# Patch matmuls moved into the setup, a re-ordered drain and fill, experts in twos, and values for four heads at a time

## The diff under test

The patch stage is gone. Its 16 blocks of matmuls stand in PE's instructions of the setup, between the steps of the setup's chain, and DVE's token writes likewise; the first loads are issued by ACT at the start. The zeroing of the expert buffer and the load of `wd` come after the fourth block. In the token stage, probabilities times values are issued for four heads at once, key tile outside and head inside. In the last pairs the scatters of pair 30 are issued within the body of pair 32, and the end of attention of the last pair is mixed with the routing of the one before. In the expert stage two experts share the PE array, by column halves (gate, up) and by row halves (down); the turn of the next four experts stands between gate/up and down, loads have four buffers, and tanh with two DVE steps becomes Silu with one. In the last stage's fill, `rstd` calls stand between gathers.

```diff
@@ setup_phase
         @block.scalar
         def _(act):
+            act.dma_start(wtok[:, :, :], d["wtok"]).then_inc(wl, 16)
+            for n in range(2):
+                act.dma_start(pat[n][:, :, :], d["xpat"][n]).then_inc(loaded[n], 16)
...
+            act.wait_ge(mm[1], 2)
+            act.dma_start(m.wd[:, :, :, :], d["wd"]).then_inc(wdl, 16)
+            for n in range(SLOTS1 // 2048):
+                act.dma_start(d["buf1"][2048 * n:2048 * n + 2048, :].rearrange("(p a) c -> p (a c)", p=128),
+                              zrow[:, :]).then_inc(zs, 16)
...
+        BLOCK_AFTER = {0: 10, 2: 11, 4: 12, 6: 13, 7: 14}
...
+            def patches(i):
+                n = i % 2
+                pe.wait_ge(loaded[n], 16 * (i // 2) + 16)
+                if i >= 2:
+                    pe.wait_ge(tok_ready[n], i // 2)
+                for k in range(KCH):
+                    last = T.matmul(tps[n][:, :], lhsT=wtok[:, k, :], rhs=pat[n][:, k, :],
+                                    start=(k == 0), stop=(k == KCH - 1))
+                last.then_inc(mm[n], 1)
+
+            pe.wait_ge(wl, 16)
+            patches(0)
+            patches(1)
             pe.wait_ge(ld, 16 * len(loads))
...
+            patches(2)
             pe.wait_ge(bv_ready, 1)
...
                 last.then_inc(power_mm, 1)
+                if k in BLOCK_AFTER:
+                    patches(BLOCK_AFTER[k])
...
+            patches(15)
             pe.wait_ge(hk, 32)
@@ token_phase
                 if ahead:
                     patches(r + 2)
+                if not front:
+                    send_rows(r - 2, xf2[p], sli2[p], scattered[p], range(TILES))
                 if back:
                     rstd2(r - 1)
+                if not front:
+                    send_rows(r - 2, xf2[p], sli2[p], scattered[p], range(TILES, 2 * TILES))
...
-                for hh in (2 * e, 2 * e + 1):
-                    for kt in range(2):
-                        n = ROWS - kt
+                for kt in range(2):
+                    n = ROWS - kt
+                    for hh in range(4):
                         last = T.matmul(xb[32 * hh:32 * hh + 32, 0:HALF],
...
+                    if h == 0 and back:
+                        weighted_values(q, 3, vx2[1 - p])
+                    if h in (2, 4, 6):
+                        weighted_values(r, h // 2 - 1, vx2[p])
                     turned(r, h)
-                    if h > 0:
-                        weighted_values(r, h - 1, vx2[p])
-                    elif back:
-                        weighted_values(q, 7, vx2[1 - p])
@@ expert_phase, TensorE
+            def gate_up(r):
+                for q in two:
+                    pe.wait_ge((xa_ready, xd_ready)[q], r + 1)
+                    if r >= 1:
+                        pe.wait_ge(h_ready, 2 * r + q - 1)
+                    for k in two:
+                        for x in two:
+                            last = T.matmul(gps[q][EH * x:EH * x + EH, k, :],
+                                            lhsT=w13[r % BUFS][:, 2 * q + x, EH * k:EH * k + EH], rhs=xT[q][:, x, :],
+                                            start=True, stop=True, tile_position=(0, EH * x))
+                    last.then_inc(gu_mm, 1)
...
+            turn(0)
+            for r in range(N):
+                gate_up(r)
+                if r + 1 < N:
+                    turn(r + 1)
+                down(r)
@@ layer_phase, GpSimd
-            for f in (1, 2):
-                indices(f, f % 2)
-                for n in range(NK):
-                    gather(f % 2, n)
-            rstd(1)
-            passes(pool, body)
+            indices(1, 1)
+            for n in range(NK):
+                gather(1, n)
+            indices(2, 0)
+            for n in range(NK):
+                if n == 3:
+                    rstd(1)
+                gather(0, n)
+            first_body()
+            passes(pool, body, 2)
```

More of the change, by code:

```diff
@@ L160, in setup_phase @@
 def setup_phase(nc, m, d, ctx):
[L164 to L169, removed]
     with ExitStack() as own:
@@ L178, in sem @@
             return sems[-1]
+        NT = GB * NPATCH // 2
         ps = [own.enter_context(nc.psum_tensor(f"setup_ps{n}", [128, 512], F32)) for n in range(4)]
+        tps = [own.enter_context(nc.psum_tensor(f"tok_ps{n}", [128, NT], F32)) for n in range(2)]
+        wtok = sb("wtok", [128, KCH, 128]); pat = [sb(f"patches{n}", [128, KCH, NT]) for n in range(2)]
         emb = sb("emb", [VOCAB, 128]); cw = sb("cw", [128, 2])
@@ L200, in setup_phase @@
         exp_done = sem("step_size_ready")
+        wl, wdl = sem("wtok_loaded"), sem("wd_loaded")
+        loaded, mm = [sem(f"patches_loaded{n}") for n in range(2)], [sem(f"patches_mm{n}") for n in range(2)]
+        tok_ready = [sem(f"tokens_ready{n}") for n in range(2)]
         scale_mm, bias_mm, bv_mm, bo_mm = sem("scale_mm"), sem("bias_mm"), sem("bv_mm"), sem("bo_mm")
@@ L230, in _ @@
                 sp.dma_start(dst, src, allow_slow_non_contiguous=True).then_inc(ld, 16)
[L231 to L248, removed]
+            for i in range(2, 2 * GROUPS):
+                sp.wait_ge(mm[i % 2], i // 2)
+                sp.dma_start(pat[i % 2][:, :, :], d["xpat"][i]).then_inc(loaded[i % 2], 16)
         @block.gpsimd
@@ L254, in _ @@
         def _(act):
+            act.dma_start(wtok[:, :, :], d["wtok"]).then_inc(wl, 16)
+            for n in range(2):
+                act.dma_start(pat[n][:, :, :], d["xpat"][n]).then_inc(loaded[n], 16)
             act.wait_ge(ld, 16 * len(loads))
             nc.scalar.activation(zc[:, 0:1], ls[:, :], ACT.Exp).then_inc(exp_done, 1)
+            act.wait_ge(zz, 1)
+            act.wait_ge(mm[1], 2)
[3 more added lines that the diff above has]
+                              zrow[:, :]).then_inc(zs, 16)
+            act.dma_start(d["y1"][SLOTS1:SLOTS1 + 128, :], zrow[:, 0:128]).then_inc(zs, 16)
+            act.dma_start(d["kpad"][0:1, 0:SEQ], zrow[0:1, 0:SEQ]).then_inc(kst, 16)
+            act.wait_ge(kern_ready, 1)
+            act.dma_start(d["kpad"][0:1, SEQ:SEQ + SEQP], krow[:, :]).then_inc(kst, 16)
+            act.wait_ge(kst, 32)
+            for a in range(2):
+                src = bass.AP(tensor=d["kpad"].tensor, offset=ROWS * (1 - a), ap=[[1, ROWS], [1, SEQP]])
+                act.dma_start(hank[:, a, :], src).then_inc(hk, 16)
+            act.wait_ge(zs, 16 * (SLOTS1 // 2048 + 1))
+            act.wait_ge(wdl, 16)
+        BLOCK_AFTER = {0: 10, 2: 11, 4: 12, 6: 13, 7: 14}
         doublings = []
@@ L318, in _, with tokens @@
             step = Steps(dve, own_step)
+            pos = m.posT[:, None, 1:1 + NPATCH].broadcast_to([128, GB // 2, NPATCH])
+            def tokens(i):
+                n = i % 2
+                dve.wait_ge(mm[n], i // 2 + 1)
+                V.scalar_tensor_tensor(
+                    out=m.tok[:, NT * i:NT * i + NT].rearrange("p (b t) -> p b t", b=GB // 2),
+                    in0=tps[n][:, :].rearrange("p (b t) -> p b t", b=GB // 2),
+                    scalar=m.tokb[:, 0:1], in1=pos, op0=ALU.add, op1=ALU.mult).then_inc(tok_ready[n], 1)
             dve.wait_ge(ld, 16 * len(loads))
+            tokens(0)
+            tokens(1)
             dve.wait_ge(scale_mm, 1)
@@ L472, in setup_phase @@
     nc.all_engine_barrier()
[L475 to L525, removed]
 def token_phase(nc, m, d, ctx):
@@ L670, in rstd2, with send_rows @@
                 nc.gpsimd.tensor_tensor(rs2[:, :], vv2[:, :], nhalf[:, :], ALU.pow).then_inc(rs2_ready, 1)
-            def send_rows(s, xf, sli, scattered):
+            def send_rows(s, xf, sli, scattered, part=range(2 * TILES)):
                 pool.wait_ge(slot_ready, s + 1)
                 pool.nop(nofuse=True)
-                for n in range(2 * TILES):
+                for n in part:
                     nc.gpsimd.indirect_dma_start(
@@ L801, in weighted_values, with heads_back @@
                                         start=(kt == 0), stop=(kt == 1))
-                if e == 1:
-                    last.then_inc(pv_mm, 1)
-            def heads_back(q, osb):
+                last.then_inc(pv_mm, 1)
+            def heads_back(q, osb, pb):
                 pe.wait_ge(o_ready, 4 * q + 4)
@@ L937, in _ @@
             last = PAIRS
-            weighted_values(last, 7, vx2[last % 2])
+            weighted_values(last, 3, vx2[last % 2])
             normed2(last - 1, xf2[(last - 1) % 2])
+            heads_back(last, osb2[last % 2], at)
             router(last - 1)
+            heads_normed(last, at)
             gate_up(last - 1)
             shared_out(last - 1)
+            attention_out(last, at)
             positions(last - 1)
@@ L945, in _ @@
             pe.wait_ge(pos_read, last)
-            heads_back(last, osb2[last % 2])
-            heads_normed(last)
-            attention_out(last)
             normed2(last, xf2[last % 2])
@@ L1302, in _ @@
             passes(dve, body)
-            routed(PAIRS - 1)
-            step = Steps(dve, own_b, STEPS_B * PAIRS)
```

(145 more changed lines are left out.)

131 lines of the change are left out of this document (56 added, 75 removed).

## The computation

```python
h = _L0_tok_ref(x, ...)           # tokens = patches(64, 64, 2352) @ W.T + b, times pos_embed
h = jnp.concatenate([h, _L0_txt_ref(x_txt, ...)], axis=1)   # quantized embedding, causal conv of 2, relu
h = h + _L0_attn_ref(_layernorm(h), ...)   # 8 heads; logits q.k * d**-0.5 - pscale * |qp - kp|**2; softmax; @ v; @ wo
h = h + _L0_ffn_ref(_layernorm(h), ...)    # 64 experts of hidden 64, capacity 256, top 2, and a shared expert
h = h + _L1_attn_ref(_layernorm(h), ...)   # norm, state-space layer over time, gelu, gated output
h = h + _L1_ffn_ref(_layernorm(h), ...)    # 8 experts of hidden 256, top 2

# _L0_ffn_ref, the routed part
buf = jnp.zeros((E, CAP, d)).at[flat_e, pos].set(x_pairs, mode='drop')
h = jax.nn.silu(jnp.einsum('ecd,edh->ech', buf, w1)) * jnp.einsum('ecd,edh->ech', buf, w3)
y = jnp.einsum('ech,ehd->ecd', h, w2)
y_pairs = jnp.where(valid, y[flat_e, jnp.minimum(pos, CAP - 1)], 0.0)
```

## Where the time went without the edit

| | us |
|---|---|
| time, median of 3 runs | 2951.18 (2950.0 to 2953.58) |
| profiled execution's own time | 2948.1 |
| its span | 2945.8 |
| PE busy | 2657.6 (90%) |
| DVE busy | 1858.8 (63%) |
| POOL busy | 1603.7 (54%) |
| ACT busy | 1304.2 (44%) |
| matmuls of the patches, L511 | 135.3 in 608 records |
| probabilities times values, L798 | 226.6 in 2048 records |
| scatters of routed rows, L676 | 563.4 in 256, 2.201 each |
| gathers of expert rows, L1572 | 566.0 in 256, 2.211 each |

### Profiler output for the unedited kernel

How to read it: one execution, slowest core, us unless ns; L and a number is a source line. 1 busy time by engine, 2 the same in 40 slices (tenths; PEclk the granted TensorE clock), 3 DMA queues, 4 the chain that set the end, 5 groups by cost and what they waited for, 6 DMA issues and landing times. The chain is left out here.

```text
span 2945.8 us, 46619 instructions
## 1 busy us (share of the span) xinstructions
PE 2657.6 (90%) x14510; PEld 1720.4 (58%) x14510; DVE 1858.8 (63%) x5343; ACT 1304.2 (44%) x3076; POOL 1603.7 (54%) x1004
## 2 busy tenths in 40 slices
PE   2796999999999999999947728999999999999998
PEld 2684566666666666666625515555555555555565
DVE  4001156666666666666643347888888888888862
ACT  0001467777777777777614413333333333333332
POOL 0001025555555555555560088777777777777721
PEclk9996599999999999999958958999999999999999
DMA  6471000000000000000006512222222222222210
GB/s 237 150 283 50 3 8 17 16 16 15 14 13 12 11 10 9 8 8 6 5 5 189 155 21 61 65 64 63 63 67 64 64 61 61 61 61 61 61 50 30
DMA packets 191473, 163.12 MB, mean 55 GB/s; under 512 B 114486, under 2 KB 178823, under 8 KB 183866
## 3 DMA queue, kind: packets, MB, share of 16 engines
q1 hardware_dynamic: 60090, 130.94, 12.6%
q0 software_dynamic: 114688, 23.11, 5.6%
q10 hardware_dynamic: 16640, 8.39, 0.9%
HBM read 128.46 MB, written 36.28 MB: 56 GB/s over the span
## 5 line engine op out<-in xcount | busy, mean ns | idle before, releaser
L676 POOL DMA_INDIRECT scratch_buf<-xf,slot_i x256 | 563.4, 2201 | 75.3 <-issue 75.3
L1572 POOL DMA_INDIRECT s_gathered<-scratch_y,s_slots x256 | 566.0, 2211 | 54.3 <-issue 51.5
L1779 ACT ACTIVATE s_silu<-s_gate_ps 128x388 f32<-128x388 f32 x512 | 252.3, 493 | 668.0 <-PE s_gate_ps L1680 665.6
L1149 DVE TENSOR_REDUCE minus_maxima<-scores 97x4 f32<-97x772 f32 x256 | 246.1, 961 | 323.7 <-PE scores L770 316.7
L1685 PE MATMUL s_up_ps<-s_x_expert,tok 128*128 128x388 f32 x1024 | 418.7, 491 | 10.8 <-POOL s_x_expert L1581 10.8
L1680 PE MATMUL s_gate_ps<-s_xgT,tok 128*128 128x388 f32 x1024 | 427.8, 499 | 0.6
L1948 DVE TENSOR_TENSOR s_hidden<-s_silu,s_up_ps 128x388 f32<-128x388 f32 x512 | 286.1, 563 | 218.1 <-PE s_up_ps L1685 204.0
L1693 PE MATMUL s_moe_ps<-s_hidden,wd 128*128 128x388 f32 x1024 | 417.9, 490 | 0.0
L1000 ACT ACTIVATE probs_rows<-scores,minus_maxima 97x193 f32<-97x193 f32 x1024 | 345.7, 427 | 48.8 <-DVE minus_maxima L1149 48.8
L1007 ACT ACTIVATE probs<-scores 97x776 f32<-97x776 f32 x256 | 209.2, 817 | 239.0 <-PE scores L783 238.1
L1581 POOL TENSOR_TENSOR s_x_expert<-s_xgT,s_w_all 128x388 f32<-128x388 f32 x256 | 261.2, 1022 | 82.1 <-PE s_up_ps L1685 51.6
(11 more groups left out here) (322 smaller groups left out, 4005.3 us busy)
## 6 DMA issues: line engine op xcount, KB each, us to landing
s_w_all<-scratch_buf SPq DMA_DIRECT2D x32, 1552.0 KB, 6.2
patches<-in_xpat SPq DMA_DIRECT2D x16, 2432.0 KB, 8.9
scratch_buf<-zrow SPq DMA_DIRECT2D x8, 1024.0 KB, 27.1
x_rows<-scratch_buf SPq DMA_DIRECT2D x16, 512.0 KB, 4.4
scratch_y<-x_out ACTq DMA_DIRECT2D x16, 512.0 KB, 6.3
scratch_buf<-xf,slot_i POOLq DMA_INDIRECT x256, 5.2
x_w<-in_w SPq DMA_DIRECT2D x16, 256.0 KB, 6.3
s_gathered<-scratch_y,s_slots POOLq DMA_INDIRECT x256, 6.5
```

The costliest lines, as they stand in the source:

```text
L676: nc.gpsimd.indirect_dma_start(out=d["buf1"], out_offset=bass.IndirectOffsetOnAxis(ap=sli[:, n:n + 1], axis=0), in_=xf[:, n % TILES, :], i ...
L1572: nc.gpsimd.indirect_dma_start(out=ga2[p][:, n, :], out_offset=None, in_=d["y1"], in_offset=bass.IndirectOffsetOnAxis(ap=sl2[p][:, n:n + 1 ...
L1779: A.activation(sg[k % 2][:, :], g_ps[k % 2][:, 0:COLS], ACT.Silu).then_inc(sg_ready, 1)
```

## On the chip

Run time went down by 4.4%.

The changed kernel takes 2826.48 us (median of 4 runs, 2802.47 to 2830.56) against 2952.38 us before (median of 4): ratio 0.9557, 95% interval 0.9502 to 0.9612, some 126 us less. The four times of the changed kernel spread over 28 us and follow the mean granted clock of the execution: 2802.5 us at 0.947, 2830.6 us at 0.923. Before, the four spread over 4.5 us.

A forecast was written before the change was run, and what follows sets the result against it. The prediction took TensorE to bound the kernel in three long stretches, with waits for other engines' chains between them. Its terms, 65 + 30 + 20 + 45 + 15 = 175 us off, gave 2776 us, range 2705 to 2845.

The forecast's parts named there:

- Patches behind the setup: Setup: the patch stream starts near 20 us, when first loads land, and hides most of the setup's chain; 65 us less.
- TensorE is full, so what it saves counts: Token loop over pairs: TensorE is full, so time saved there comes off the total; 39 us, counted as 30.
- Column groups, the size of that saving: Probabilities times values: 32-column groups already overlap; sixteen in a row save perhaps a fifth, 19 ns for each of 64 records.
- Drain: Stretch 1520 to 1540 us, GpSimd busy for 17.42 us: one batch of eight row scatters moves forward; 20 us less.
- Experts: Expert stage: two side by side halve gate, up and down column time; four experts go from 8 us to 5; 45 us.
- Fill of the last stage: Last stage's start: five gathers fewer stand ahead of the first rstd, and later ones come earlier; 15 us less.
- The forecast's slower case: Gaps between interleaved patch blocks halve the clock, blocks run to 290 us, experts gain nothing; about 2990 us; chance slower 0.03.

## Review

### Why the total held and two of its five steps did not

The main cause: the setup with the patch matmuls inside it and the experts in twos. With these two alone the kernel took 2850.4 us, 96 us under the kernel before as timed along with it (2946.5 us), out of the 126 us that the whole change gave (2826.5 against 2952.4 us). The forecast was 2776 us with a range of 2705 to 2845, and 2826 lies in its upper part: the sign held, and 175 us of gain were 126. That it stayed in the range is luck in part: by the traces four of the five terms were too large, by 13, 14, 9 and 29 us, and one was too small by 8; and the loop's gain came in another place than was forecast.

- **Patches behind the setup, forecast 65 us: right mechanism, too large; 52 us.** The patch matmuls begin 83 us earlier (14.7 instead of 97.6 us), but their stream takes 167 us instead of 143. The sum took its old length. The setup's own matmuls stand in the stream now (15.0 us of TensorE), and the patch matmuls are busy 8.9 us longer, with the granted clock at 0.95 in the mean and at 0.50 in parts (40 to 44 us is one). The waits for patch loads are by themselves not the reason: behind the first block they are 8.3 us, and were 7.7. The two long ones, 3.4 and 4.6 us, lie between 60 and 100 us, where the DMA engines are full (0.99 and 1.02) with the zeroing of the expert buffer beside the patch loads; the blocks behind them took 10.2 and 10.7 us instead of 8.4, with the clock at half in part.
- **"TensorE is full, so what it saves counts": this step failed.** The change saved far more than the forecast's fifth: sixteen records take the 0.87 us that eight took, 3.2 us in a body, 101 us in all. The loop got 16 us shorter, and that gain came at its start (next point); its steady part grew. Two things took the saving there. First, a body stays at about 35.95 us, as TensorE then waits for the other engines: with this part of the change alone, a body went from 36.73 to 35.95 us, with 3.5 us in it in which TensorE stood (for the longest waits: statistics 1.2, normed heads 0.9, exponentials 0.8, turned rows 0.4 us), and the kernel took 2916.7 us, 29 less than before. Secondly, in the changed kernel the granted clock falls from 1.00 to 0.50 (2.4 to 1.2 GHz) right behind such waits, for a part of each body from about 780 us on, and the body is 37.55 us, longer than before the change. With matmuls that nobody reads put into the waits, the clock stayed at 1.00, the body was 35.94 us and the kernel took 2785.3 us: 41 us less than the changed kernel, or 31 us by the ratios to the kernel before (0.9451 and 0.9557). The forecast named the clock only as a risk of the setup. The Trainium skill, TensorE: Matmul & The Clock Gate, section HAM oscillation — how this bites in real kernels, says that a kernel whose matmuls come in bursts with waits between can fall back to the slow clock again and again. The changed kernel's trace agrees from about 780 us on, with 0.50 in a part of each body and no single wait ahead of it above 0.85 us in the stretch shown. With the new order alone, waits of this kind came with a clock of 1.00 in nearly all bodies, so they are not the whole condition.
- **The start of the loop, which the forecast didn't have.** From GpSimd's first residual add the loop is 13 us shorter. Its first three bodies took 104.9 us instead of 134.2, with the granted clock back from 0.50 to 1.00 first at about 245 us instead of 340, while the rest of the loop grew by 16 us. With the setup and the experts alone the first three bodies took 133.0 us, and with the new order of probabilities times values alone 116.3, so the new order has a share in it. Why the clock comes back sooner isn't shown.
- **Column groups, the size of that saving.** The forecast took the groups for overlapping already and much of the pitch for weight loads, and so counted a fifth. With the key tile outside and four heads inside, neighbours lie in four different groups, and the pitch from record to record fell from 99 to 49 ns. The Trainium skill, TensorEngine Tiling (Array Packing), section Theoretical Speedup, gives up to fourfold for a small dimension of 32. By the patch matmuls, which use all columns (38 records of 256 columns in 8.37 us, 220 ns each), 194 columns would take some 167 ns, an estimate; so the old order had 1.7 of the fourfold and the new one has 3.4. The order and the number of heads were changed together, and no run parts them.
- **Drain, forecast 20 us: right mechanism, mis-sized; 11 us.** Of the batch of eight scatters that moved forward, only four left the stretch behind the last head: GpSimd's records there went from 26 to 22. At 2.45 us from scatter to scatter that is 9.8 us. No run changed the drain alone.
- **Experts, forecast 45 us: right, a little small; 53 us.** From first to last gate/up matmul it went from 117.1 to 64.1 us. TensorE does 204 records in 20 us where it did 104, and the DMA engines are full (1.10): both are at their limit there now. The stage's other edits (the turn moved, four buffers, Silu for tanh) came with it in every run, so their shares aren't parted.
- **Fill of the last stage, forecast 15 us less: wrong sign; 14 us more.** The step counted gathers ahead of the first rstd, and didn't follow the queues behind it. VectorE's combine of pair 2 stands ahead of pair 1's gelu, and the gathers that it waits for now land later; GpSimd's second rstd stands ahead of pair 3's gathers, and it waits 13.80 us for pair 1's chain to end. With the old order put back, the stretch from the stage's first matmul to the first up matmul took 92.6 us, as it did before the change (92.2), against 106.1.

The forecast's slower case, 2990 us, isn't the sum of its own terms: a stream that ends 49 us later instead of 65 us of gain, no gain in the experts, and the other three terms kept (65 us) come to some 2935 us.

What stays open: how often the clock falls. The same loop ran nearly all its bodies without such a fall with the old setup, the old drain and the old experts around it (1 of 29 above 37.2 us), and 16 of 28 bodies slow in the changed kernel; with the old gather order, which comes after the loop, it was 9 of 28. The times of these three kernels spread over 19 to 28 us; those with the waits filled, and those with the setup and the experts alone, over some 4 us; the kernel before over 4.5 us in four executions and 14.7 us in seven others. So it differs from run to run, and these runs don't show what decides it.

### What to carry to other kernels

A saving on the fullest engine counts only until the next chain shows: before taking it in full, add up how far each wait of that engine is from being exposed, and expect less than the saving. On TensorE an exposed wait cost twice in this kernel, once as a wait and once as a slower clock, so read the granted clock in slices of 2 us, not as a mean; where it falls, matmuls that nobody reads, put just ahead of the waits, can be worth more than they cost. When an operation is moved forward in a queue, follow what now stands behind it in that queue, and what other queues wait for there.

### What the runs showed of the hardware that was not expected

- Matmuls in 32-column groups, ordered so that neighbours use different groups, ran at 49 ns a record; with two heads at a time and the key tile inside it was 99 ns, though each record is the same (median 329 ns in both).
- About 3 us of added matmuls in a body of 36 us made the kernel 31 to 41 us faster (by the ratios to the kernel before, or by the times) and cut the spread of its times from 28 to 4 us.
- The granted clock at the start of the token loop first came back to 1.00 some 95 us earlier in the changed kernel (245 instead of 340 us), though the loop begins only 55 us earlier. The first three bodies took 29 us less, more than the loop gained in all.
- The last stage's loop has two steady rhythms, bodies of 36.04 and 36.92 us in turn, or all of 36.92 us. The second came in one of the runs, in the kernel with setup and experts alone, and cost it 10 us.
